# Expert rows added into the output by accumulating transfers, and no combining stage

### What is the reference?

```python
def _routing(x2d, gate_w):
    logits = x2d @ gate_w.T
    rw = jax.nn.softmax(logits.astype(jnp.float32), axis=-1)
    scores = jax.nn.sigmoid(logits.astype(jnp.float32))
    _, sel = jax.lax.top_k(scores, TOP_K)
    w = jnp.take_along_axis(rw, sel, axis=-1)
    w = w / w.sum(axis=-1, keepdims=True)
    return (w.astype(x2d.dtype), sel)

def _moe(x2d, Wg, Wu, Wd, cw):
    g = jnp.einsum('th,ehi->eti', x2d, Wg)
    u = jnp.einsum('th,ehi->eti', x2d, Wu)
    a = jax.nn.silu(g) * u * cw.T[:, :, None]
    return jnp.einsum('eti,eih->th', a, Wd)
...
large = _moe(x, Wg, Wu, Wd, cw_large)      # 32 experts, inner width 192
small = _moe(x, cWg, cWu, cWd, cw_small)   # 16, shared by pairs, inner width 128
...
x = x + (large + SMALL_SCALE * small)
```

### What does the change do?

`combine` is gone. `bitnet` stores `x` into the output as soon as each of its tiles is done. `route` turns the expert weights into a 128 x 16 x 32 table and writes it beside the rows, so that a row in `rows` has 512 + 32 floats; padding entries of the lists now name 128 spare rows behind the tokens, one for each partition. In `experts`, VectorE multiplies the hidden values by each row's weight for the tile's expert, and GpSimd adds each tile's output rows into the output in device memory by an indirect transfer with an add (`compute_op=ALU.add`). The add of an expert's first tile waits until all earlier adds have landed; those of one expert, which name different tokens, don't wait for each other. Row and output buffers are four instead of two, in the space of `x`, and a gather is issued five tiles before the add beside it in GpSimd's program. The core of the diff:

```diff
+            sp.dma_start(S["rows"][TOKENS:TOKENS + P, :], S["zrow"][:].bitcast(F32)).then_inc(S["x_stored"], 16)
+            for i in range(TILES):
+                sp.wait_ge(x_done, done(i + 1))
+                sp.dma_start(S["out"][i * P:(i + 1) * P, :], S["x"][:, i, :]).then_inc(S["x_stored"], 16)
...
+            sp.wait_ge(blank, 1)
+            sp.dma_start(S["lists"].rearrange("(p a) b -> p (a b)", p=P), S["list"][:, 0:E * JT]).then_inc(zeroed, 16)
...
+            sp.wait_ge(weighed, 1)
+            sp.dma_start(S["rows"][0:TOKENS, C:ROW].rearrange("(n p) e -> p n e", p=P), weight[:]).then_inc(weight_out, 16)
             sp.wait_ge(listed, 16)
+            sp.wait_ge(weight_out, 16)
...
+            nc.gpsimd.iota(S["list"][:], pattern=[[0, E * JT + 1]], base=TOKENS, channel_multiplier=1).then_inc(blank, 1)
...
+            then(v.tensor_tensor(weight[:], exps[:], chosen[:], ALU.mult))
+            then(v.tensor_reduce(total[:], weight[:], AX.X, ALU.add))
+            then(v.reciprocal(rtotal[:], total[:]))
+            v.tensor_tensor(weight[:], weight[:], rtotal[:].unsqueeze(2).to_broadcast([P, TILES, E]), ALU.mult).then_inc(weighed, 1)
...
-                last = v.tensor_tensor(hot2[:, i, :, :], hot[:, i, :, :], base[:].unsqueeze(1).to_broadcast([P, K, E]), ALU.mult)
-            then(last)
-            then(v.tensor_reduce(slotf[:], hot2[:], AX.X, ALU.add))
-            then(v.tensor_scalar(slotf[:], slotf[:], float(P * RANK), None, ALU.mult))
-            then(v.tensor_tensor(slotf[:], slotf[:], rank[:], ALU.add))
-            v.tensor_scalar(S["slot"][:], slotf[:], 1.0 / RANK, None, ALU.mult)
...
+        x = flat[:, XS * C:XS * (C + ROW)].rearrange("p (a c) -> p a c", a=XS)
...
+            pool.sem_inc(targeted, LEAD)
+            for n in range(XS):
+                nc.gpsimd.dma_start(S["out"][TOKENS + n * (P // XS):TOKENS + (n + 1) * (P // XS), :],
+                                    S["zrow"][n * (P // XS):(n + 1) * (P // XS), 0:C].bitcast(F32)).then_inc(added[n], 16)
+
+            def gather(t, n):
+                c = look(pool, S["tile_col"], t, 0, E * JT)
+                pool.wait_ge(xl_done, done(t - XS + 1))
+                nc.gpsimd.tensor_copy(idx[:, n:n + 1], S["list"][:, bass.ds(c, 1)]).then_inc(indexed, 1)
                 pool.wait_ge(indexed, done(t + 1))
                 pool.sem_inc(index_ready, 1)
-                nc.gpsimd.indirect_dma_start(x[:, par, :], None, S["rows"], bass.IndirectOffsetOnAxis(idx[:, par:par + 1], 0),
-                                             bounds_check=TOKENS - 1).then_inc(gathered[par], 16)
+                nc.gpsimd.indirect_dma_start(x[:, n, :], None, S["rows"], bass.IndirectOffsetOnAxis(idx[:, n:n + 1], 0),
+                                             bounds_check=TOKENS + P - 1).then_inc(gathered[n], 16)
+
+            def add(four, n):
+
+                t = four * XS + n
+                c = look(pool, S["tile_col"], t, 0, E * JT)
+                new_expert = look(pool, S["tile_first"], t, 0, 16)
+                pool.wait_ge(added[n], four * 16 + 16)
+                nc.gpsimd.tensor_copy(to[:, n:n + 1], S["list"][:, bass.ds(c, 1)]).then_inc(targeted, 1)
+                pool.wait_ge(targeted, done(t + 1))
+                pool.wait_ge(y_done, done(t + 1))
+                for back in range(1, XS):
+                    if not isinstance(four, int) or four or n >= back:
+                        pool.wait_ge(added[(n - back) % XS], (four + (n - back) // XS) * 16 + 16 + new_expert)
+                pool.sem_inc(target_ready, 1)
+                nc.gpsimd.indirect_dma_start(S["out"], bass.IndirectOffsetOnAxis(to[:, n:n + 1], 0), y[:, n, :], None,
+                                             bounds_check=TOKENS + P - 1, oob_is_err=True,
+                                             compute_op=ALU.add).then_inc(added[n], 16)
 
             end = look(pool, S["tile_end"], 0, E, LISTED)
-            gather(0, 0)
-            gather(1, 1)
-            gather(2, 0)
-            with pool.Fori(1, LISTED // 2) as tt:
-                with pool.If(end > tt * 2):
-                    gather(tt * 2 + 1, 1)
-                    gather(tt * 2 + 2, 0)
+            pool.wait_ge(S["x_stored"], 16 * (TILES + 1))
+            for t in range(XS + 1):
+                gather(t, t % XS)
+            for n in range(XS):
+                pool.wait_ge(added[n], 16)
+            for n in range(XS):
+                gather(n + XS + 1, (n + 1) % XS)
+                add(0, n)
+            with pool.Fori(1, E // XS - 1) as four:
+                for n in range(XS):
+                    gather(four * XS + n + XS + 1, (n + 1) % XS)
+                    add(four, n)
+            with pool.Fori(E // XS - 1, LISTED // XS) as four:
+                for n in range(0, XS, 2):
+                    with pool.If(end > four * XS + n + XS):
+                        for par in range(2):
+                            gather(four * XS + n + par + XS + 1, (n + par + 1) % XS)
+                    with pool.If(end > four * XS + n):
+                        for par in range(2):
+                            add(four, n + par)
+            for n in range(XS):
+                pool.wait_ge(gathered[n], 16 * (E // XS + (n < 1)))
+            for n in range(XS):
+                pool.wait_ge(added[n], (end + XS - 1 - n) // XS * 16 + 16)
...
-                    act.wait_ge(stored[1 - par], tt * 16 + par * 16)
-                    nc.scalar.activation(y[:, 1 - par, :], ps_y[1 - par][:], ACT.Copy).then_inc(y_done, 1)
-                    act.wait_ge(y_done, done(t))
-                    act.dma_start(S["results"][bass.ds((t - 1) * P, P), :], y[:, 1 - par, :]).then_inc(stored[1 - par], 16)
+                    act.wait_ge(added[(n - 1) % XS], (four + (n - 1) // XS) * 16 + 16)
+                    nc.scalar.activation(y[:, (n - 1) % XS, :], ps_y[1 - par][:], ACT.Copy).then_inc(y_done, 1)
...
+            def rows_low(four, n):
+                t, par = four * XS + n, n % 2
+                e = look(dve, S["tile_expert"], t, 0, E - 1)
+                dve.wait_ge(a_done, done(t - 1))
+                dve.wait_ge(gathered[n % XS], (four + n // XS) * 16 + 16)
+                nc.vector.tensor_copy(weight[:, par:par + 1], x[:, n % XS, bass.ds(C + e, 1)])
                 dve.wait_ge(xh_done, done(t + 1))
                 nc.vector.tensor_tensor(xl[:, par, :], ps_x[:], xh[:, par, :].bitcast(F32), ALU.subtract).then_inc(xl_done, 1)
...
+                    nc.vector.scalar_tensor_tensor(out=a[:, par, 0:2 * P], in0=ps_u[par][:, 0:2 * P], scalar=w,
+                                                   in1=sg[:, par, 0:2 * P], op0=ALU.mult, op1=ALU.mult)
+                    nc.vector.scalar_tensor_tensor(out=a[:, par, 2 * P:3 * P].rearrange("p (h n) -> p h n", h=2),
+                                                   in0=ps_u[par][:, 2 * P:WIDE].unsqueeze(1).to_broadcast([P, 2, REST]), scalar=w,
+                                                   in1=sg[:, par, 2 * P:WIDE].unsqueeze(1).to_broadcast([P, 2, REST]),
+                                                   op0=ALU.mult, op1=ALU.mult).then_inc(a_done, 1)
...
-def combine(nc, A, S, out):
...
-            for i in range(TILES):
-                for k in range(K):
-                    dve.wait_ge(fetched[i % DEPTH][k], 16 * (i // DEPTH + 1))
-                    if k:
-                        dve.wait_ge(added, K * i + k)
-                    nc.vector.scalar_tensor_tensor(out=S["x"][:, i, :], in0=row[i % DEPTH][k][:], scalar=weight[:, i, k:k + 1],
-                                                   in1=S["x"][:, i, :], op0=ALU.mult, op1=ALU.add).then_inc(added, 1)
-
-        @block.sync
-        def _(sp):
-            for i in range(TILES):
-                sp.wait_ge(added, K * (i + 1))
-                sp.dma_start(flat[i * P:(i + 1) * P, :], S["x"][:, i, :]).then_inc(stored, 16)
-            sp.wait_ge(stored, 16 * TILES)
...
-        combine(nc, A, S, out)
```

More of the change, by code:

```diff
@@ L971, in route @@
         shift = sem("r_shift")
+        exp_done = sem("r_exp")
+        weighed = sem("r_weighed")
+        weight_out = sem("r_weight_out")
         tabled = sem("r_tabled")
@@ L1097, in step @@
                 pe.wait_ge(routed, done(i + 1))
[L1098 removed]
+                nc.tensor.matmul(ps_r[par][:], S["tri"][:], col(chosen, i), start=True, stop=False)
                 nc.tensor.matmul(ps_r[par][:], S["ones"][:], before[:, par, :], start=False, stop=True).then_inc(ranked, 1)
@@ L1109, in _ @@
             pe.wait_ge(tabled, 1)
-            for k in range(3):
+            for k in range(4):
                 last = nc.tensor.transpose(ps_tab[0:1, k * P:(k + 1) * P], tab[:, k:k + 1], S["ident"][:])
@@ L1291, in experts @@
         index_ready = sem("e_index_ready")
-        gathered = [sem(f"e_gathered{i}") for i in range(2)]
+        gathered = [sem(f"e_gathered{i}") for i in range(XS)]
+        targeted = sem("e_targeted")
+        target_ready = sem("e_target_ready")
```

(46 more changed lines are left out.)

143 lines of the change are left out of this document (43 added, 100 removed).

### What did one profiled run look like?

One profiled execution on the slowest core, in us unless ns is written; L12 is line 12 of the kernel. 1 busy time (PEld: TensorE's weight loads), 2 busy tenths in 40 slices (PEclk: granted clock), 3 DMA queues, 4 the chain that ended last, 5 costly groups with the idle time before them and its releaser, 6 DMA issues. The chain is left out here.

```text
span 1283.7 us, 26925 instructions
## 1 busy us (share of the span) xinstructions
PE 967.4 (75%) x5997; PEld 794.0 (62%) x6016; DVE 834.5 (65%) x1684; ACT 692.1 (54%) x1196; POOL 552.8 (43%) x559
## 2 busy tenths in 40 slices
PE   5986989388888876750799999989899899985000
PEld 5986889134444435540688888878788788874000
DVE  6996998388888856654635646455646656562754
ACT  4996989577787753221634645455646555551000
POOL 3798998244444434674212222222222122220776
PEclk9998999699999985555799999999999899998555
DMA  6355331300000001113953647273555655552777
GB/s 217 127 181 172 117 118 34 131 1 1 0 0 0 0 1 58 49 34 97 277 166 116 204 131 226 87 236 123 182 177 155 197 180 171 173 172 90 211 236 207
DMA packets 112181, 162.18 MB, mean 126 GB/s; under 512 B 13984, under 2 KB 63520, under 8 KB 112000
## 3 DMA queue, kind: packets, MB, share of 16 engines
q1 hardware_dynamic: 86960, 102.53, 25.6%
q0 software_dynamic: 13648, 38.06, 10.6%
q10 hardware_dynamic: 11520, 20.98, 4.4%
HBM read 127.67 MB, written 33.85 MB: 126 GB/s over the span
## 5 line engine op out<-in xcount | busy, mean ns | idle before, releaser
L1421 POOL COPY e_index<-s_list 128x1 uint32 x81 | 29.9, 369 | 365.3 <-PE ps_rows_T L1445 358.2
L792 POOL TENSOR_TENSOR hidden_ln<-hidden,s_ln 128x512 f32<-128x512 f32 x64 | 89.9, 1406 | 130.6 <-DVE hidden L840 130.6
L1424 POOL DMA_INDIRECT e_rows<-rows,e_index x81 | 94.2, 1163 | 71.5 <-POOL e_index L1421 71.5
L1579 DVE TENSOR_TENSOR e_rows_T_low<-ps_rows_T,e_rows_T_high 128x512 fp32r<-128x512 f32 x81 | 55.7, 688 | 100.5 <-ACT e_rows_T_high L1526 96.7
L1454 PE MATMUL ps_e_gate<-e_gate_up_high,e_rows_T_high 128*128 x320 | 113.8, 356 | 0.0
L1548 ACT ACTIVATE e_out<-ps_e_out 128x512 f32<-128x512 f32 x80 | 47.2, 590 | 107.2 <-PE ps_e_out L1459 107.2
L1454 PE MATMUL ps_e_up<-e_gate_up_high,e_rows_T_high 128*128 x320 | 99.6, 311 | 0.9 <-DVE e_gate_up_low L1571 0.7
L1455 PE MATMUL ps_e_gate<-e_gate_up_low,e_rows_T_high 128*128 x320 | 100.0, 313 | 0.0
L1456 PE MATMUL ps_e_gate<-e_gate_up_high,e_rows_T_low 128*128 x320 | 99.6, 311 | 0.0
L1571 DVE TENSOR_TENSOR e_gate_up_low<-e_stage_gate_up,e_gate_up_high (+1 forms) x64 | 61.3, 957 | 58.4 <-ACT e_gate_up_high L1520 57.3
L1456 PE MATMUL ps_e_up<-e_gate_up_high,e_rows_T_low 128*128 x320 | 99.1, 310 | 0.0
(11 more groups left out here) (225 smaller groups left out, 3195.8 us busy)
## 6 DMA issues: line engine op xcount, KB each, us to landing
results<-e_out ACTq DMA_DIRECT2D x80, 256.0 KB
e_stage_gate_up<-in_L_ffn_Wg SPq DMA_DIRECT2D x32, 384.0 KB, 5.4
e_stage_gate_up<-in_L_ffn_Wu SPq DMA_DIRECT2D x32, 384.0 KB, 6.1
s_x<-in_gate_T SPq DMA_DIRECT2D x16, 512.0 KB, 5.4
s_x<-in_up_T SPq DMA_DIRECT2D x16, 512.0 KB, 5.1
s_x<-in_down_T SPq DMA_DIRECT2D x16, 512.0 KB, 5.1
e_stage_down<-in_L_ffn_Wd SPq DMA_DIRECT2D x32, 256.0 KB, 3.9
e_stage_down<-in_L_ffn_Wd SPq DMA_DIRECT2D x64, 128.0 KB, 4.2
```

Of the source, the lines that this page charges most:

```text
L792: nc.gpsimd.tensor_tensor(hp[:, par, n * 512:(n + 1) * 512], h[:, n % 2, :], S["ln"][:, n * 512:(n + 1) * 512], ALU.mult).then_inc(hp_done, 1)
L1424: nc.gpsimd.indirect_dma_start(x[:, par, :], None, S["rows"], bass.IndirectOffsetOnAxis(idx[:, par:par + 1], 0), bounds_check=TOKENS - 1). ...
L1579: nc.vector.tensor_tensor(xl[:, par, :], ps_x[:], xh[:, par, :].bitcast(F32), ALU.subtract).then_inc(xl_done, 1)
```

### How long did it take before?

| | before |
|---|---|
| median of 3 runs | 1285.08 us (1283.21 to 1285.99) |
| the profiled execution | 1285.41 us, its span 1283.7 us |
| TensorE busy, of the span | 967.4 us, 75% |
| VectorE, ScalarE, GpSimd busy | 834.5, 692.1, 552.8 us |
| indirect gathers into `e_rows` | x81, median 4.2 us to landing |
| stores of `e_out` to `results` | x80, 256 KB each |
| stores of `r_mixed` to `rows` | x16, 256 KB each, 2.0 us to landing |
| indirect gathers into `c_row` | x64, 1123 ns of GpSimd each, median 4.3 us to landing |
| all DMA traffic | 162.18 MB, mean 126 GB/s |

### What was predicted before the run?

TensorE was taken to bound the experts' stage, while it idles in the combining stage behind indirect gathers. Sum: 1285.1 - 101 + 9 + 7 + 2 = 1202 us, range 1188 to 1236 us.

### Faster or slower?

Change in run time: -6.0%.

| | before | after |
|---|---|---|
| median time | 1285.53 us (4 runs, 1283.21 to 1288.74) | 1209.14 us (4 runs, 1207.59 to 1209.36) |
| ratio, 95% interval | | 0.9402, 0.9379 to 0.9424 |
| span of the profiled execution | 1283.7 us | 1207.3 us |
| last expert output evicted, from the first | 552.3 us (629.8 to 1182.1) | 567.6 us (629.1 to 1196.7) |
| end of the span behind that last eviction's start | 101.6 us | 10.6 us |

A forecast was written before the change was run, and what follows sets the result against it.

The forecast's parts named there:

- The end that falls away: Behind the last expert output's eviction: the combining stage is removed from the end, about 101 us less.
- The transfer that stays at the end: End of the kernel: one last accumulating transfer remains, issue plus up to twice a gather's landing, about 9 us.
- The start of the experts' stage: Before the first gather: expert weights written as 2048 pieces (4 us) and four zero fills (3 us visible), 7 us added.
- Contention in the stage: Experts' stage: 80 added transfers of 256 KB on half idle engines and more GpSimd work per tile, 2 us allowed.
- Gathers five tiles ahead: Experts' stage: gathers hold nothing up, so issuing them five tiles ahead buys nearly nothing.
- The rival: Experts' stage: accumulating transfers over 8.2 us per tile, one after another, fill 656 us; about 1290 us; chance of slower 0.06.

### Why was the prediction right?

The change is faster by 76 us because the combining stage and its wait are gone from the end: the span ended 101.6 us after the start of the last expert output's eviction, now 10.6 us. The prediction said 1202 us with a range of 1188 to 1236, and 1209.1 us were measured. Its terms, one by one:

- **The end that falls away** was put at 101 us. Right: all of it was work behind the last expert output (64 gathers on GpSimd, the weighted sums, the stores), and none of it has come back elsewhere as a stage.
- **The transfer that stays at the end** was put at 9 us, from issue and twice a gather's landing. 10.0 us were measured from the end of the last eviction, but for another reason, so the agreement is luck. The adding transfer lands after 5.0 us (median), less than was allowed; with one row of 2 KB in its place the end takes 10.7 us. What lasts is GpSimd's own program: it goes on through the loop for the tiles that this input doesn't have, and then drains. The sequencer's instructions at the loop's end and at the block's end, from 1197 us on (ns min/median/max, first and last start in us):

```profile
L1470 POOLq COMPARE_BRANCH  x5: 48/53/61, 1198.2 to 1203.1; - x5
```

```profile
L1257 POOLq DRAIN  x1: 3050/3050/3050, 1204.1 to 1204.1; - x1
```

  Four empty rounds from 1198.2 to 1203.1 us and a drain from 1204.1 to 1207.1 cover nearly all of the time to the span's end at 1207.3. The last packet of GpSimd's queue ended at 1202.9 us, before the rounds did, so the landing is hidden.

- **The start of the experts' stage** was put 7 us later, 4 for writing the expert weights in 2048 short pieces and 3 for the zero fills ahead of the first gather. Wrong: the first expert output comes 0.7 us earlier. The write of the weights is issued 0.44 us behind the read of the list and the stage's first load follows 4.4 us after it, as it did 4.3 us after the list's read before; the two overlap. The first gather is 1.65 us later, but the rows' eviction waits for ScalarE's preparation of the first weights, and starts at 611.46 us instead of 611.40.
- **Contention in the stage**, of the added transfers with the rest, was put at 2 us, since the DMA engines were half idle and GpSimd's time per tile fitted in a tile's pace. This is the term that was mis-sized: the stage got 15.3 us longer, 567.6 against 552.3 us. The adding transfers are the reason. With a store of one row in place of each, the stage takes 551.8 us and the kernel 1190.7, a ratio of 0.9279 against 0.9402, 15.8 us; with the same scatters without the addition it takes 560.0 us, so the scatter and the addition cost about half each. (By the stages, 8.2 us stay and 7.6 go with the addition.) The prediction looked at two things, and neither carries the cost. The load on the DMA engines doesn't: with a quarter of the weights' bytes they were used 0.49 of the time, less than before the change (0.53), and the adds still cost 13.5 us. GpSimd's time doesn't show up as a wait either: it grew by 1.7 us a tile (114.6 to 238.0 us busy from 640 to 1150 us), less than the 3.5 allowed, and no wait of TensorE or ScalarE is put down to a gather or an add. VectorE's longer work for each tile isn't the main part: its new look-up, left out, gave 3.6 us, an amount that the intervals hardly resolve.

To add, the transfer has to read its target as well as its source. The Trainium skill, "Collectives: The Full Stack", section "The bandwidth ceiling: the fold count and why AG ≠ RS ≠ AR", says of the reducing step of a collective between cores that it is slower than a copy not because of the addition, which the DMA engines make, but because of the second source read. The trace agrees that the engines are held longer: at the same 43.84 MB in the list, GpSimd's queue takes 19.1% of the 16 engines with the addition and 11.2% without it, though here the packets are also half as large. By that page's rule the cost would be one of the engines' throughput; with a quarter of the weights' bytes, and so with more of that throughput free, the adds cost nearly the same here, 13.5 us against 15.8.

- **Gathers five tiles ahead** were said to buy nearly nothing, because no gather held TensorE up before. Wrong for the kernel after, though the reading of the waits was right for the one before. There, GpSimd's program had only gathers in this stage. Now an add stands between any two of them and waits for its tile's output and, at a new expert, for the adds before it. With the gathers issued three tiles before the add beside them instead of five, the kernel took 1328.0 us, a ratio of 1.0346: TensorE waited 110 us for rows, and its granted clock fell to a mean of 0.90 of 2.4 GHz in the stage, a mix of both levels (1.2 and 2.4 GHz). A gather then stands behind the add of the tile four before its own, where the change has it six behind. In the kernel after, a tile's output is evicted 22.0 us after its rows are turned, and the gather behind its add follows 3.9 us later and lands in 4.6, 30.5 us in all; four paces of 7.2 us are too few for that, six leave room. The early gathers are what makes the change a gain at all: 121 us lie between these two distances, more than the combining stage took; distances between them, and a distance as before the change without the adds, were not tried.
- **The rival**, adds at over 8.2 us a tile one after another, did not come: an issue takes 1.6 us, a landing 5.0 us, and the adds of one expert overlap. GpSimd waited 66.9 us in all for earlier adds; ScalarE never waited for one of the four output buffers from 630 to 1195 us.

The misses partly cancel: 7.7 us too much at the start (7 forecast, -0.7 measured), 13.3 too little in the stage (2 and 15.3), and 1.0 too little at the end (92 forecast, 91.0 measured) make 6.6 of the 7.1 us between 1202 and 1209.1.

What stays open is the way in which the adds slow the stage. Of what TensorE, ScalarE and VectorE do, the one thing found that differs is the time of the look-ups, by which each engine's sequencer loads a tile's expert or list column from a small table in SBUF; they take about 0.3 us and at times over 1 us. TensorE's idle time in front of the turning of rows is 25.0 us after the change and 14.6 with one-row stores, and 13.5 of the 25.0 stand behind slow look-ups. From 630 to 1165 us, worked out from the records of the traces (time above the median, in us, TensorE / ScalarE / VectorE / GpSimd):

```
kernel before         2.4 /  7.4 /  3.9 /  5.2
kernel after         14.7 / 15.3 / 23.3 / 25.2
one-row stores        0.4 /  0.6 /  1.0 /  0.5
scatter, no addition  3.6 / 19.9 / 11.3 / 14.1
a quarter of weights 12.0 / 20.6 / 22.5 / 24.4
```

That it follows the adds, and not the weights, fits; so does the smaller sum without the addition, where the stage got back half of its loss. But the kernel before had 18.9 us of it in a stage as short as that with one-row stores. Putting TensorE's look-ups behind the turning of rows gained 1.3 us, within the interval, and 13 look-ups for two tiles instead of 18 on three engines gained 3.7 us, which fits a cost spread over all of them and doesn't prove it. Moving or preloading all look-ups was not tried, and no run tells the transfers' packets from GpSimd's longer work to issue them.

### What carries over to other kernels?

A stage at the end in which TensorE is idle is worth its whole length when its work can go under a stage that TensorE bounds, even if that work then costs more: 91 us were saved at the end for 15 in the stage. When a new kind of transfer joins a queue's program, the distance of the old ones must be counted anew, in the order of that program and from what each entry waits for; an idle queue before the change says nothing of it. A free DMA engine doesn't make a transfer free: its neighbours' look-ups, buffers and waits are to be compared too, and the cheapest test is to shrink the transfer and keep all its waits.

### What did the runs show of the hardware?

- A register load from a table in SBUF takes 0.27 to 0.31 us (median, on every engine) and at times over 1 us, up to 1.38, on TensorE's, ScalarE's, VectorE's and GpSimd's sequencers alike. In the kernel after, from 630 to 1165 us, of 339 such loads that began while a packet of an output transfer was in flight 26% took over 0.4 us, and of 556 others 15%; in the kernel before, 20% of 97 and 6% of 593. Of those that no output or weight packet touched from start to end, it was none of 275 in the kernel after. With one-row stores, none of 918 was slow. The Trainium skill, "DMA: Bandwidth & Descriptors", section "Latency and other measured facts", gives about 600 ns as the floor of such a load; here the shortest took 271 ns, so the measurement decides.
- GpSimd's copy of one index column took 0.18 us at best in all kernels, with a median of 0.19 us in the kernel before, 0.71 us in the kernel after and 0.20 us with the scatter that doesn't add.
- An indirect transfer with an addition sends each row of 2 KB as a packet of its own, and its issue takes GpSimd 1.64 us (median); without the addition two rows go in one packet, and the issue takes 1.05 us.
- GpSimd's way from an output's eviction to the end of the program costs about 10 us even when the last transfer is 2 KB: four empty loop rounds of 1.2 us each, and a drain of 3.05 us after the change, 3.66 with the 2 KB stores and 4.64 with the scatter that doesn't add.
